# Graph aggregation and expert network on one core: eighteen groups of bins in place of fifteen

**Trace summary.** How to read it: one execution, slowest core, us unless ns; L and a number is a source line. 1 busy time by engine, 2 the same in 40 slices (tenths; PEclk the granted TensorE clock), 3 DMA queues, 4 the chain that set the end, 5 groups by cost and what they waited for, 6 DMA issues and landing times.

```text
span 1595.0 us, 25908 instructions
## 1 busy us (share of the span) xinstructions
PE 1279.8 (80%) x8179; PEld 841.9 (53%) x8179; DVE 1197.4 (75%) x3476; ACT 868.3 (54%) x1623; POOL 805.0 (50%) x864
## 2 busy tenths in 40 slices
PE   3868885557687778888878878898888998788998
PEld 3746652345454445455545545554555666565665
DVE  9999985566667666777777877777778887777865
ACT  7887451344455435454445544555545665555685
POOL 3000006666556666666666666666666556656300
PEclk9969997778799988999999999999999999999999
DMA  9301135333232332333333333343333323332200
GB/s 292 99 0 53 54 100 170 109 98 103 83 103 86 110 91 87 111 88 100 102 89 113 87 90 113 87 116 87 89 111 88 107 83 107 88 105 86 74 11 11
DMA packets 82235, 150.86 MB, mean 95 GB/s; under 512 B 16855, under 2 KB 55034, under 8 KB 82100
## 3 DMA queue, kind: packets, MB, share of 16 engines
q0 software_dynamic: 39840, 108.84, 23.8%
q1 hardware_dynamic: 42260, 40.36, 8.0%
HBM read 129.87 MB, written 19.27 MB: 94 GB/s over the span
## 4 chain that ended last, share of the span: by engine, by line
PE 47%; DVE 24%; issue 12%; another core or an unknown queue 8%; ACT 7%; DVEq 2%; ACTq 0%
PE PA L1555 11%; PE PB L1571 11%; DVE acc L1071 5%; PE PL L1589 4%; DVE zz L837 4%; PE PT L1589 4%; PE PN L1589 3%; DVE zz L838 3%; DVE onehot L1002 2%; DVE xt L1190 2%; ACT PB L742 2%; PE PN L1505 2%; PE PT L1505 1%; PE PT L1504 1%
## 5 line engine op out<-in xcount | busy, mean ns | idle before, releaser
L544 POOL DMA_INDIRECT gbuf<-xn_hilo,dsti x830 | 790.3, 952 | 667.5 <-issue 196.8
L741 ACT ACTIVATE h<-PB,bnt,bns 128x512 f16<-128x512 f32 (+3 forms) x240 | 167.7, 699 | 325.9 <-remote 177.5
L1555 PE MATMUL PA<-yT,wsplit 128*128 128x512 f16 (+3 forms) x1440 | 318.1, 361 | 13.0 <-issue 9.4
L1571 PE MATMUL PB<-h,wsplit 128*128 128x512 f16 (+3 forms) x1440 | 300.3, 347 | 5.6 <-issue 5.6
L730 ACT ACTIVATE h<-PA,bnt,bns 128x512 f16<-128x512 f32 (+3 forms) x240 | 167.8, 699 | 215.8 <-remote 104.2
L1555 PEld LDWEIGHTS PA<-yT,wsplit 128*128 128x128 f16 x1440 | 143.3, 103 | 114.9 <-issue 31.3
L1173 DVE TENSOR_TENSOR h<-PB,h 128x512 f16<-128x512 f32 (+3 forms) x240 | 139.9, 587 | 84.8 <-ACT PB L742 64.5
L1571 PEld LDWEIGHTS PB<-h,wsplit 128*128 128x128 f16 x1440 | 141.2, 101 | 98.3 <-issue 13.0
L1002 DVE TENSOR_SCALAR onehot<-iota_row,srel 128x128 f16<-128x128 f16 x830 | 178.2, 267 | 0.0
L1167 DVE TENSOR_TENSOR h<-PA,h 128x512 f16<-128x512 f32 (+3 forms) x240 | 139.5, 587 | 40.2 <-ACT PA L731 31.8
L1071 DVE TENSOR_TENSOR acc<-acc,PN 128x256 f32 x276 | 114.0, 413 | 71.9 <-issue 23.8
(11 more groups left out here) (250 smaller groups left out, 1856.5 us busy)
## 6 DMA issues: line engine op xcount, KB each, us to landing
gbuf<-xn_hilo,dsti POOLq DMA_INDIRECT x830
xt<-x_whole_bins SPq DMA_DIRECT2D x49, 128.0 KB
out<-xt SPq DMA_DIRECT2D x49, 128.0 KB
acc<-in_x SPq DMA_DIRECT2D x4, 1536.0 KB
x_whole_bins<-acc SPq DMA_DIRECT2D x4, 1536.0 KB, 11.8
xn_hilo<-xt SPq DMA_DIRECT2D x24, 256.0 KB, 2.1
h<-in_L_ffn_W SPq DMA_DIRECT2D x9, 256.0 KB, 4.3
zz<-in_L_ffn_W SPq DMA_DIRECT2D x5, 256.0 KB
```

The costliest lines, as they stand in the source:

```text
L544: pool.indirect_dma_start(gbuf[:, k % SLOTS, :], None, xn_dram, bass.IndirectOffsetOnAxis(dsti[:, k:k + 1], 0)).then_inc(gat[k % SLOTS], 16)
L741: nc.scalar.activation(h2[:, e % 2, 0, h, 0:w], PB[:, h, 0:w], ACT.Relu, bias=sh, scale=sc)
L1555: last = T_.matmul(PA[:, h, 0:w], wsp[0][:, e, k, wp, h * P:(h + 1) * P], yT[:, g % 2, yp, k, 0:w], start=n == 0, stop=n == 5)
L1571: last = T_.matmul(PB[:, h, 0:w], wsp[1][:, e, k, wp, h * P:(h + 1) * P], h1[:, e % 2, yp, k, 0:w], start=n == 0, stop=n == 5)
```

**Starting point.**

| | before |
|---|---|
| time, median of 3 runs | 1595.25 us (1594.91 to 1598.41) |
| profiled execution, span | 1595.0 us |
| TensorE busy | 1279.8 us (80%) |
| VectorE busy | 1197.4 us (75%) |
| ScalarE busy | 868.3 us (54%) |
| GpSimd busy | 805.0 us (50%) |
| gathers | 830, 952 ns each on GpSimd |
| first and last gather start | 235.82 us, 1496.96 us |

**Task.**

```python
def _L0_gnn_ref(x, edge_row, edge_col, W1, b1, W2, b2):
    agg = jax.ops.segment_sum(x[edge_col], edge_row, num_segments=N_NODES)
    h = agg + (1.0 + EPS) * x
    return (h @ W1 + b1) @ W2 + b2
...
def _L0_ffn_ref(x, Wr, br, W1, b1, ..., Wo, bo):       # 8 experts of 256 -> 256 -> 256 -> 256
    w = softmax(mean(x, axis=0) @ Wr + br)
    h = relu(bn(einsum('bfd,edh->bfeh', x, W1) + b1))
    h = relu(bn(einsum('bfeh,ehk->bfek', h, W2) + b2))
    y = einsum('bfeh,ehd->bfed', h, Wo) + bo
    return einsum('bfed,fe->bfd', y, w)
x = x + _L0_gnn_ref(_layernorm(x), src, dst, ...)      # x: 6250 x 256 f32; 100000 edges
x = x + _L0_ffn_ref(_layernorm(x)[None], ...)[0]
```

**Change tried.** The list of group sizes is replaced. The sum is 49 bins in both; the buffers keep their size (`GT = 4`). The entries' plan, the halves of a group (a group of one or two bins has one half, of three or four two) and the widths of L1, L2 and their evictions follow from the list.

```diff
 GT = 4
-GS = [1, 2, 3, 3] + [GT] * 7 + [3] * 4
+GS = [1, 2, 2, 2] + [3] * 14
 G = len(GS)
 FIRST = [sum(GS[:g]) for g in range(G + 1)]
```

**Predicted.** No engine was taken as full; evenly running gathers, one each 1.51 us, marked the pace. About half of 19 us for the middle, 10 us, with early groups and VectorE's slack adding nothing, gave 1605 us, range 1587 to 1626.

**After the run.** Slower: a run takes 1.5% more time than it did.

The kernel takes 1618.29 us (median of 4 runs, 1614.15 to 1625.51) against 1595.08 us before: a ratio of 1.0148 with a 95% interval of 1.0116 to 1.0179, so 23 us slower. The profiled execution has a span of 1614.8 us.

The account below looks back on a forecast made before the run.

Parts of the forecast that it names:

- it would be slower: Whole kernel: 1605 us predicted; slower by over 0.2% had a chance of 0.6, within 0.2% 0.2, faster 0.2.
- TensorE's columns and the tail stay: Whole kernel: same TensorE columns; some 100 us of expert work after the last gather unchanged, as the last two groups stay.
- VectorE gains 14 us: 24 added steps, four evictions each, some 150 ns fixed per eviction: 14 us of VectorE busy time, most in slack.
- the middle would cost half of a bound of 19 us: Middle's 399 gathers: 0.048 us more each, 19 us at most; about half taken, 10 us.
- the discount by half: Middle: 19 us cut to 10 us, since some late-stretch loss was put to its turn from four bins to three.
- the late stretch: Late three-bin groups with three bins' entries before the change: 237/152 = 1.56 us a gather, taken as the new kernel's rate.
- the three early groups of two bins: Early in the kernel: may cost a few us more or less; no amount given.
- a group takes the time of the entries planned into it, not of its matmuls: Groups between 551 and 1256 us: 1.50 us a gather with three-bin steps, 1.51 with four-bin groups.
- the change costs nothing if the gathers alone set the pace: Middle's 399 gathers: the added 19 us would be nothing if gathers alone set the pace.
- The price that I took from the rows: Middle: 1.56 us a gather, read from late three-bin groups, against 1.51 us; 0.048 us more each.
- The fixed part of an eviction: VectorE evictions: 684 ns for four bins, 551 for three, leaving some 150 ns fixed beside 133 for a bin.

**Why the prediction was right in its direction and short in its size.**

**That it would be slower: right.** The forecast was 1605 us, 10 us over before; the kernel takes 1618.29 us, 23 us over (ratio 1.0148, 1.0116 to 1.0179). The time lies inside the forecast range.

**That TensorE's columns and the tail stay, and VectorE gains 14 us: right, but ScalarE was left out.** TensorE's busy time is 1279.4 us after and 1279.8 us before, with 576 more matmuls; the tail behind the last gather grew by 2.7 us; VectorE gained 16 us. ScalarE, which makes eight evictions a step, stood in the forecast with nothing and gained 59 us. It is busy 57% of the time; whether its longer evictions cost anything was not tried.

**That the middle would cost half of a bound of 19 us, for 399 gathers at 1.56 us in place of 1.51: short.** In the 603 us from 653 to 1256 us the new kernel has 392 gathers, 1.538 us each, which is 11 us for 399. But its three-bin groups begin earlier than that stretch: gather by gather it loses about 12 us there, and with the middle part of the change made alone (1, 2, 3, 3, 4 and twelve times 3) the kernel took 1611.74 us, 16 us over before (14 to 24 us by the interval). So the discount by half, made because some of the late stretch's loss might belong to the turn from four bins to three, was too deep. Two of the stretches were also not quite what the forecast took them for: of 551 to 653 us the last 27 us, and of 1256 to 1493 us the first 56 us, are steps of four-bin groups.

**That the three early groups of two bins "may cost a few us more or less": the term that was mis-sized most.** It stood in the sum as nothing. With the early part alone (1, 2, 2, 2, 3, 3, then four-bin groups as before) the kernel took 1605.79 us, 10 us over before; seven gathers of 137 are missing by 520 us. A group of two bins has the same eight steps as one of four. I had read no row for what such a group costs beside its entries, though the kernel before has a group of two.

**That "a group takes the time of the entries planned into it, not of its matmuls", and that the change costs nothing if the gathers alone set the pace: right of the entries, but each group has a fixed part beside them.** The groups below show that width hardly matters while gathers run, and that the fixed part, some 7 us a group, is the size of the loss. The gathers do cost much: with those after the first 18 left out, all else kept, the kernel before fell from 1580.44 us on that chip to 1343.56 us, 237 us less. But the new grouping without them took 1366.47 us, 23 us more. The price that I took from the rows came out near because the late stretch, with its three bins' entries a group, contains that fixed part whatever its mechanism.

**The main cause of the measured outcome is the number of groups, and with it of steps.** One, two and three further groups cost 10, 16 and 23 us, with TensorE's columns and the entries unchanged and its busy time within 1%. Whole groups tell the number of groups from their width, because a group's steps work off entries of groups behind it. Before the change a three-bin group that works off 68 entries takes 104.2 us, and the four-bin groups with 64 to 70 take 96.7 to 103.1 us; a four-bin group that works off 50 takes 79.1 us. After the change a two-bin group with 50 entries takes 76.0 us, and the three-bin groups with 50 to 52 take 76.0 to 80.4 us. The rows below give start and end, length, busy us and instructions of TensorE's matmuls and weight loads, VectorE, ScalarE and GpSimd, granted clock, DMA share and GB/s. They are those of the three-bin group with 68 entries and the four-bin group with 50 before, and of the two-bin group with 50 after (the rows count what touches a stretch, so some instructions more):

```profile
521.70:625.90 104.20, 77.98 (x512) 48.83 (x511) 70.11 (x231) 45.06 (x81) 65.71 (x70) 0.91 0.33 98
1232.80:1311.90 79.10, 77.06 (x514) 48.80 (x513) 66.17 (x196) 51.36 (x81) 46.60 (x51) 0.98 0.33 94
```

```profile
471.60:547.60 76.00, 55.72 (x414) 42.44 (x413) 50.73 (x177) 36.61 (x78) 47.90 (x50) 0.87 0.33 95
```

A straight line through 46 groups of four traces (before, after, and the early and the middle part of the change alone; from the fourth to the third group from last) gives an estimate of 7.4 us a group and 1.40 us an entry; it leaves 1.5 us (root mean square) a group. Three further groups at the same 830 entries are 22 us.

The cost is there without the gathers too (23 us), and with VectorE relieved of 812 one-hot matrices on top (21 us). There a group's time does go by its width (with 50 to 52 entries 75.4 us for four bins, 63 to 66 for three, 56.0 for two), so that the amounts are so near each other may be chance. In all three pairs of kernels it is time in which TensorE waits, not time in which it works. Without gathers, 20 of its 21 us more of waiting stand in the last two of a group's eight steps, where the next group is made ready. With the gathers in, the same two steps take 31.4 us in a four-bin group and 25.9 us in a three-bin group (means of six and twelve groups, from the starts of the first eviction of each step), 7.9 and 8.6 us a bin, while the other six take 17.4 and 17.5 us a bin. The kernels' own rows for one such group, before and then after:

```profile
831.00:901.70 70.70, 63.35 (x396) 38.16 (x394) 52.85 (x161) 36.27 (x59) 44.64 (x47) 0.97 0.35 101
901.70:933.50 31.80, 24.05 (x169) 15.03 (x170) 24.23 (x76) 15.47 (x25) 19.92 (x21) 0.95 0.32 92
```

```profile
861.10:912.90 51.80, 45.04 (x328) 30.95 (x326) 38.96 (x126) 30.78 (x56) 32.16 (x34) 1.00 0.35 101
912.90:938.30 25.40, 19.61 (x144) 12.84 (x143) 19.24 (x63) 13.15 (x24) 15.36 (x16) 0.93 0.30 88
```

**What stays open.** What the 7 us a group consist of. With the gathers in, leaving out the readying of the groups from the seventh on made the fifteen groups 17 us faster, 1.9 us a group, and left the two groupings 18 us apart; the last two steps of a group became shorter and the other six longer (27.4 in place of 30.5 us and 72.7 in place of 69.9, means of the seventh to the tenth group). So the readying carries some 5 of the 23 us in the real kernel at most, and no single hand-over was shown to carry the rest. Where TensorE is full, that is without gathers, the trace places the loss in the steps that ready the next group, but the readying was not left out together with the gathers, so this is read and not tested. Nor was ScalarE relieved: its evictions of 512 and 384 columns take 776 and 672 ns in the kernel before, which leaves some 360 ns that don't depend on the width, and TensorE and VectorE wait for them in every step.

**The fixed part of an eviction.** The forecast put 14 us of VectorE's busy time on it, mostly in slack; VectorE's busy time rose by 16 us, and one eviction of 384 columns takes 551 ns, as before. The Trainium skill ("VectorE: DVE Perf Modes", section "The TRN2 errata — SBUF-src ops pay a fixed extra latency per instruction") says that a large tile pays the fixed cost once and many small tiles pay it each time; 684 and 551 ns for 512 and 384 columns agree, with some 150 ns that don't depend on the width.

**What to carry to other kernels.**

Where a loop has a fixed number of steps for each group, count groups and steps before widths: a grouping that leaves the work of the busiest engine alone still cost 7 to 8 us a group in waits here. Before a price is taken from a stretch, read whole groups: their time against what they work off tells a fixed part from the rate, and a group whose width and whose load differ tells which of the two counts. Apply the price from the first group that changes, and give each part of a change its own term. That one resource paces a loop does not make a change free elsewhere: take that resource out and measure the change again.

**What the runs showed of the hardware.**

The gathers cost 237 us though their rows were there in time. In the trace of the DMA packets a gather of 128 KB lands 2.4 us after its issue (median), and, the first 26 aside, its rows lie landed for at least 15 us, 21 us at the median, before TensorE uses them. The Trainium skill ("DMA: Bandwidth & Descriptors", section "Anatomy of one DMA — SWDGE (gpsimd) path") fits such a DMA as 2.0 us and its bytes by 436e3, an estimate of 2.3 us here. The trace is near it with 2.4 us.

What the gathers do instead is seen in the timeline of the kernel before (start, length, engine, line, operation; in brackets the idle time before it):

```profile
1056.94 1.47 PE L1589 MATMUL PT<-wsplit,h 128*128 128x256 f16 x12
...
1058.25 1.46 PE L1571 MATMUL PB<-h,wsplit 128*128 128x512 f16 x6
...
1059.87 0.27 PE L1505 MATMUL PN<-gbuf,onehot 128*128 128x256 f16 x1
...
1061.47 0.95 POOL L544 DMA_INDIRECT gbuf<-xn_hilo,dsti  x1 [0.30 <-issue]
...
1063.92 0.88 DVE L1190 SCALAR_TENSOR_TENSOR xt<-PT,w,xt 128x256 f32<-128x256 f32 x2 [3.64 <-remote]
1063.99 0.78 ACT L741 ACTIVATE h<-PB,bnt,bns 128x512 f16<-128x512 f32 x1 [5.71 <-remote]
1064.29 0.95 POOL L544 DMA_INDIRECT gbuf<-xn_hilo,dsti  x1 [1.87 <-remote]
```

VectorE, ScalarE and GpSimd each wait for one of the three groups of matmuls shown (into `PT`, `PB` and `PN`), start 5.5, 4.3 and 4.2 us after the recorded end of its last matmul, and do so within 0.4 us of one another. The profile puts such waits down as `remote`, ended by no instruction that it knows. Between 300 and 1490 us they add up to 410 us on VectorE and ScalarE in 153 places; from 1500 us on, with the last gather landed, there is none, and in the kernel without the gathers there is none after 300 us. The kernel with eighteen groups has fewer of them in the same stretch, 297 us in 128 places, so they are not what the further groups add. GpSimd resumes on a cadence: 3.2, 6.1, 9.0 or 12.0 us after the last resumption for 2, 4, 6 or 8 gathers in between. The ends of matmuls are modelled in the trace, so it does not tell whether the matmuls themselves or their signals come late; what holds them back while gathers run was not tried.
